# Product-key loop: indices converted on another engine, one-hot of the right factor in its own buffer

**Profiler page.** One profiled execution on the slowest core, in us unless ns is written; L12 is line 12 of the kernel. 1 busy time (PEld: TensorE's weight loads), 2 busy tenths in 40 slices (PEclk: granted clock), 3 DMA queues, 4 the chain that ended last, 5 costly groups with the idle time before them and its releaser, 6 DMA issues. The chain is left out here.

```text
span 2710.6 us, 64808 instructions; the slowest of 8 cores (2703.4 to 2710.6 us)
## 1 busy us (share of the span) xinstructions
PE 2308.7 (85%) x25320; PEld 1688.0 (62%) x25320; DVE 2239.4 (83%) x6746; ACT 1596.2 (59%) x2746; POOL 217.4 (8%) x196
## 2 busy tenths in 40 slices
PE   4479999999999999966999875799999989779996
PEld 3167878878888877943565561688878864332323
DVE  7799999999999999638988847999999836659974
ACT  4457767777777777654666432576777751026772
POOL 3300000000000000001433330000000001010000
PEclk7589999999999999988999985999999989878998
DMA  8301000000000000010000033000000010021101
GB/s 229 99 35 68 6 6 6 6 8 6 6 6 6 6 6 4 2 55 0 1 1 1 1 84 120 4 6 6 6 8 4 2 33 1 14 80 38 45 16 45
DMA packets 63680, 72.98 MB, mean 27 GB/s; under 512 B 30928, under 2 KB 55568, under 8 KB 61968
## 3 DMA queue, kind: packets, MB, share of 16 engines
q1 hardware_dynamic: 63376, 68.84, 8.5%
HBM read 49.64 MB, written 19.19 MB: 25 GB/s over the span
## 5 line engine op out<-in xcount | busy, mean ns | idle before, releaser
L592 PEld LDWEIGHTS peer0b_psO<-peer_yTp,peer_keyin 128*128 128x128 f16 x6144 | 365.7, 98 | 36.9 <-issue 0.3
L592 PE MATMUL peer0b_psO<-peer_yTp,peer_keyin 128*128 128x128 f16 x6144 | 386.4, 220 | 0.0
L617 PE MATMUL peer0b_psX<-peer_keyout,peer0b_GP 128*128 128x256 f16 x3072 | 377.1, 273 | 0.0
L617 PEld LDWEIGHTS peer0b_psX<-peer_keyout,peer0b_GP 128*128 128x128 f16 x3072 | 283.2, 98 | 29.6
L717 ACT ACTIVATE peer0b_G<-peer0b_psO 128x512 f32<-128x512 f32 x256 | 153.1, 598 | 147.4 <-PE peer0b_psO L592 147.0
L764 DVE TENSOR_TENSOR peer0b_psO<-peer0b_G,peer0b_A 128x512 f32<-128x512 f32 x256 | 177.7, 694 | 54.3 <-ACT peer0b_G L717 54.1
L701 ACT ACTIVATE peer0b_GP<-peer0b_psO 128x512 f16<-128x512 f32 x256 | 152.4, 595 | 117.2 <-PE peer0b_psO L602 116.1
L631 PE MATMUL peer0b_psA<-peer0b_right,peer0b_left 128*128 128x64 f16 x4096 | 163.7, 195 | 40.3 <-DVE peer0b_right L790 40.3
L592 PEld LDWEIGHTS peer1b_psO<-peer_yTp,peer_keyin 128*128 128x128 f16 x3072 | 182.9, 98 | 17.8
L592 PE MATMUL peer1b_psO<-peer_yTp,peer_keyin 128*128 128x128 f16 x3072 | 193.4, 220 | 0.0
L617 PE MATMUL peer1b_psX<-peer_keyout,peer1b_GP 128*128 128x256 f16 x1536 | 188.4, 273 | 0.0
(11 more groups left out here) (442 smaller groups left out, 4731.4 us busy)
## 6 DMA issues: line engine op xcount, KB each, us to landing
peer_yTp<-yT_scratch SPq DMA_DIRECT2D x48, 128.0 KB, 2.0
all_x<-in_x SPq DMA_DIRECT2D x4, 1024.0 KB, 12.2
peer0a_raw<-in_key_inT SPq DMA_DIRECT2D x16, 256.0 KB, 3.4
yT_scratch<-peer0a_yTh SPq DMA_DIRECT2D x16, 256.0 KB, 3.8
peer0b_G<-in_key_out SPq DMA_DIRECT2D x16, 256.0 KB, 3.1
keys_scratch<-peer_keyin SPq DMA_DIRECT2D x2, 2048.0 KB, 7.9
keys_scratch<-peer_keyout SPq DMA_DIRECT2D x2, 2048.0 KB, 7.3
peer_keyin<-keys_scratch SPq DMA_DIRECT2D x2, 2048.0 KB, 14.3
```

Of the source, the lines that this page charges most:

```text
L592: mm = pe.matmul(bank(t, g)[:, j * P:(j + 1) * P], keyin[:, kp, at:at + P], yTp[:, t % RT, yp, h, :], start=(j == 0 and h == 0 and n == 0) ...
L617: mm = pe.matmul(psX[:, k, 0:D], GP[:, g % RING, gp, j * P:(j + 1) * P], keyout[:, kp, jj * D:(jj + 1) * D], start=(jj == 0 and n == 0), s ...
```

**Old kernel.**

| what | before |
|---|---|
| median of 3 runs | 2720.54 us (2712.79 to 2977.8) |
| profiled execution | 2712.67 us, span of its slowest core 2710.6 us |
| TensorE (PE) busy | 2308.7 us, 85% |
| VectorE (DVE) busy | 2239.4 us, 83% |
| ScalarE (ACT) busy | 1596.2 us, 59% |
| GpSimd (POOL) busy | 217.4 us, 8% |
| from 400 to 900 us, inside the first loop | PE 465.86, DVE 469.85, ACT 354.46 us of 500; granted clock 1.00 |

**Computes.**

```python
s, i = jax.lax.top_k(sim, k)                     # k = 8, over nk = 64, for left and right
ix, iy = (i[0], i[1])
all_scores = (sx[..., :, None] + sy[..., None, :]).reshape(b, n, h, k * k)
all_idx = (ix[..., :, None] * nk + iy[..., None, :]).reshape(b, n, h, k * k)
scores, pk = jax.lax.top_k(all_scores, k)
idx = jnp.take_along_axis(all_idx, pk, axis=-1)
o = jnp.einsum('bnd,bnhkd->bnhk', inputs, key_in[idx])
o = jax.nn.gelu(o, approximate=False) * jax.nn.softmax(scores, axis=-1)
return jnp.einsum('bnhk,bnhkd->bnd', o, key_out[idx])
```

**Patch.** VectorE's conversion of the 32-bit indices to 16-bit floating point becomes two activations on ScalarE, and the left indices are doubled there. The comparison of the right index with 32 is made once into `upper` and once more inside the instruction that writes `cat[:, 0]`; for the second token of a pair the 32 is no longer added to the index but taken from the table that it is compared with, which GpSimd writes once per layer for either half of the partitions. The one-hot of the right factor goes to a buffer of its own, `spot`, from which both parts are multiplied, and the last product has no drain ahead of it.

```diff
-            upper = b.sb("upper", [P, 2, HK], F16)
+            upper = b.sb("upper", [P, HK], F16)
+            iota_right = b.sb("iota_right", [P, 2 * NJ], F16)
+            spot = b.sb("spot", [P, HM, 2 * NJ], F16)
...
+                    pool.wait_ge(consts, 1)
+                    for s in range(2):
+                        pool.iota(iota_right[64 * s:64 * s + 64, :], [[1, 2 * NJ]], base=-NJ * s, channel_multiplier=0,
+                                  allow_small_or_imprecise_dtypes=True).then_inc(consts, 1)
+                    pool.wait_ge(consts, 3)
...
+                            if g == 3 and has(t + 3):
+
+                                act.wait_ge(sim_used, t + 4)
+                                turned = topf[:].rearrange("p k r -> p r k")
+                                act.activation(turned[:, 0:H, :], topi[:, 0:H, :], ACT.Copy, scale=2.0)
+                                act.activation(turned[:, H:2 * H, :], topi[:, H:2 * H, :], ACT.Copy).then_inc(topf_ready, 1)
...
-                            dve.tensor_tensor(cells(right[:, h, 0]), count(NK), row(1, NK), ALU.is_equal)
+                            dve.tensor_tensor(cells(spot[:]), count(iota_right, NK), row(1, NK), ALU.is_equal)
                         elif stage == 2:
                             dve.drain()
-                            dve.tensor_tensor(cells(right[:, h, 1]), cells(right[:, h, 0]), row(3, NK), ALU.mult)
+                            dve.tensor_tensor(cells(right[:, h, 1]), cells(spot[:]), row(3, NK), ALU.mult)
                         else:
-                            dve.drain()
-                            dve.tensor_tensor(cells(right[:, h, 0]), cells(right[:, h, 0]), row(2, NK), ALU.mult
+                            dve.tensor_tensor(cells(right[:, h, 0]), cells(spot[:]), row(2, NK), ALU.mult
                                               ).then_inc(factors_ready, 1)
...
                             dve.drain()
-                            dve.tensor_copy(topf[:].rearrange("p k r -> p r k"), topi[:])
                             for r in range(H):
...
                         elif g == 5:
+                            dve.wait_ge(topf_ready, u + 1)
...
-                            dve.tensor_scalar(upper[:, 0, :], ixy[:, 1, :], float(NJ), None, ALU.is_ge)
-                            dve.tensor_scalar(upper[:, 1, :], ixy[:, 1, :], float(NJ), 1.0, ALU.is_ge, ALU.subtract)
+                            dve.tensor_scalar(upper[:], ixy[:, 1, :], float(NJ), None, ALU.is_ge)
...
-                            dve.scalar_tensor_tensor(out=cat[:, 0, :, :], in0=twice(ixy[:, 0, :]), scalar=2.0,
-                                                     in1=twice(upper[:, 0, :]), op0=ALU.mult, op1=ALU.add)
-                            dve.scalar_tensor_tensor(out=cat[:, 1, :, :], in0=upper[:], scalar=-float(NJ),
+                            dve.scalar_tensor_tensor(out=cat[:, 0, :, :], in0=twice(ixy[:, 1, :]), scalar=float(NJ),
+                                                     in1=twice(ixy[:, 0, :]), op0=ALU.is_ge, op1=ALU.add)
+                            dve.scalar_tensor_tensor(out=cat[:, 1, :, :], in0=twice(upper[:]), scalar=-float(NJ),
                                                      in1=twice(ixy[:, 1, :]), op0=ALU.mult, op1=ALU.add)
```

More of the change, by code:

```diff
@@ L501, in peer_ffn @@
             high_ready, rest_ready, parts_ready = b.sem("high_ready"), b.sem("rest_ready"), b.sem("parts_ready")
-            neg_ready = b.sem("neg_ready")
+            neg_ready, topf_ready = b.sem("neg_ready"), b.sem("topf_ready")
             consts = b.sem("consts")
@@ L772, in cells, with count @@
                             return ap.rearrange("p m (c r) -> p m c r", r=RUN)
-                        def count(width):
-                            return (iota128[:, 0:width].rearrange("p (c r) -> p c r", r=RUN).unsqueeze(1)
+                        def count(table, width):
+                            return (table[:].rearrange("p (c r) -> p c r", r=RUN).unsqueeze(1)
                                     .broadcast_to([P, HM, width // RUN, RUN]))
@@ L781, in factors @@
                             wait_count(dve, built, NG * (u - 1) + (NG // 2) * (h + 1))
-                            dve.tensor_tensor(cells(left[:, h]), count(P), row(0, P), ALU.is_equal)
+                            dve.tensor_tensor(cells(left[:, h]), count(iota128, P), row(0, P), ALU.is_equal)
                         elif stage == 1:
-                            dve.tensor_tensor(cells(right[:, h, 0]), count(NK), row(1, NK), ALU.is_equal)
+                            dve.tensor_tensor(cells(spot[:]), count(iota_right, NK), row(1, NK), ALU.is_equal)
                         elif stage == 2:
                             dve.drain()
-                            dve.tensor_tensor(cells(right[:, h, 1]), cells(right[:, h, 0]), row(3, NK), ALU.mult)
+                            dve.tensor_tensor(cells(right[:, h, 1]), cells(spot[:]), row(3, NK), ALU.mult)
                         else:
-                            dve.drain()
-                            dve.tensor_tensor(cells(right[:, h, 0]), cells(right[:, h, 0]), row(2, NK), ALU.mult
+                            dve.tensor_tensor(cells(right[:, h, 0]), cells(spot[:]), row(2, NK), ALU.mult
                                               ).then_inc(factors_ready, 1)
@@ L900, in _ @@
                     dve.tensor_scalar(neg_ident[:], ident16[:], -1.0, None, ALU.mult).then_inc(neg_ready, 1)
-                    dve.wait_ge(consts, 1)
+                    dve.wait_ge(consts, 3)
                     run(dve, step)
```

**Outcome.** The kernel now needs 0.64% less time.

| what | before | after |
|---|---|---|
| ratio of the times | 1 | 0.9936, 95% interval 0.9908 to 0.9964 |
| profiled execution | 2712.67 us | 2702.15 us |
| VectorE busy | 2239.4 us | 2215.6 us |
| ScalarE busy | 1596.2 us | 1624.2 us |
| TensorE busy | 2308.7 us | 2308.1 us |

The kernel became about 17 us faster (0.64% of 2712.67 us); the interval leaves 10 to 25 us. The medians of all runs, 2729.61 us before and 2708.03 us after, also hold runs in which one die had a lower clock; the ratio leaves those out.

A forecast was written before the change was run, and what follows sets the result against it. It took TensorE and VectorE to set the token loop's tile in turns; 48 tiles x 0.32 us (cast and one drain) = 15 us off earlier times of 2713 to 2720 us gave 2702 us, range 2688 to 2717.

The forecast's parts named there:

- Which savings count: Token loop, mid-tile: TensorE waits 0.95 us once a tile for the last right factor, so 0.32 us saved ahead counts.
- Who sets the tile: Token loop of the two product-key layers: TensorE and VectorE take turns in setting a tile of about 32.5 us.
- The cast: VectorE's index cast, between the Gelu wait and the awaited right factor: holds the engine only 0.15 us, though listed with 0.44.
- The drain: VectorE, ahead of the second half's last product: without it the right factor overlaps the maxima's tail, saving 0.15 to 0.2 us.
- The end of the tile: VectorE already waits 0.16 us for the Gelu there, so savings at that place become a longer wait.
- the second comparison: VectorE's comparison with 32 at the tile's end: its removal saves 0.17 us, which becomes a longer Gelu wait.
- the other drain: VectorE, ahead of the first half's last product: its removal only lengthens the wait for the Gelu; no size given.
- ScalarE: right that it fits: ScalarE takes two 64-element activations, 0.26 us each, where it had waited 0.83 us, so they should fit.
- the strongest way to a slower kernel: ScalarE's two activations delay the low-part copy; TensorE gets its banks 0.5 us later per tile, giving 2730 us.
- The sum: Token loops, 32 and 16 tiles: 48 x 0.32 = 15 us gained, giving 2702 us.

**Why the prediction was right.**

**Main cause.** The change made the kernel about 17 us faster (ratio 0.9936, 0.9908 to 0.9964) because it takes 0.32 us off a full tile of the token loop (32.49 to 32.17 us), in the one stretch of VectorE's work that TensorE waits for: from VectorE's last wait for the Gelu to the right factor of the tile's second half, without which TensorE cannot build the next weights. Two things left that stretch, the cast of the indices and one drain: with it the factor started 0.07 us after the listed end of the instruction ahead, the maxima over the 64 sums, and without it 0.09 us before that end. Putting only these two things back, while the new buffer and the new table stayed, brought the full tile to 32.49 us again and took 13.8 of the 16.5 us that the two loops had gained. Putting back what else was removed from VectorE, 0.25 us per tile, left the full tile at 32.17 us and took 1.0 us.

**Which savings count: right.** The prediction said that TensorE waits once a tile for the right factor, 0.95 us, so that a smaller saving ahead of it passes through whole. The wait fell to 0.59 us. With the drain alone back it was 0.78 us and the loops 7.7 us longer, and with the drain and the cast back it was 0.91 us.

**Who sets the tile: incomplete.** The prediction had TensorE and VectorE taking turns. At the end of a tile it is ScalarE that both wait for. In the changed kernel it works from 599.10 to 606.69 us with no idle time listed, two loads of function tables of 1.28 us each among it; TensorE waits 1.5 us in each tile for a copy at the end of that stretch, before the change and after it, and VectorE's wait for the Gelu ends in the same stretch. The change does not touch this, so the forecast did not suffer. What a shorter stretch of ScalarE would bring was not tried.

**The cast: right.** It was taken at 0.15 us, the time from its start to the next instruction's, and not at its listed 0.44 us. With the cast alone back a full tile was 0.13 us longer and the loops 6.0 us. The Trainium skill, Perfetto Trace Analysis, section Optimizing Scalar/DVE Operations, says of the fixed overhead of a VectorE instruction that its profiled latency is about twice the time for which the engine is busy, since the write acknowledgement overlaps the next instruction. The trace agrees that the end of a listed length overlaps the next instruction; the whole listed length of this cast was three times what it cost (0.44 against 0.13 to 0.15 us).

**The drain: right.** Estimated at 0.15 to 0.2 us, it cost 0.19 us per full tile when it alone was put back: 0.16 us in the step from the start of the maxima to that of the factor, and a factor listed 0.02 us longer.

**The end of the tile: right.** The prediction held that the second comparison and the other drain only lengthen the wait for the Gelu. They save 0.25 us of VectorE per tile, 12 us over 47 tiles if all of it counted. In a full tile nothing came through: with them undone alone VectorE's wait for the Gelu was 0.17 instead of 0.42 us and the tile still 32.17 us, and with them left alone the tile was 32.49 us. Undone alone they cost 1.0 us in all, in the first three tiles of each loop, where it fills. Left alone, with the new buffer and the new table, they brought 2.7 us: 0.9 us in those first tiles, and 1.7 us because eight full tiles of the kernel before had been longer than the others, five of them with idle gaps of VectorE that have no listed cause. Whether the change has to do with where such gaps fall was not tried. The Trainium skill, Perfetto Trace Analysis, section Identifying the Most-Contended Engine, tells one to optimize the engine with the highest occupancy first. The trace agrees only in part: VectorE had it, 470 of 500 us in the loop, yet the place within the tile decided whether its saved time counted.

**ScalarE: right that it fits.** Two activations had been taken at 0.26 us each. From the start of ScalarE's copy of the high part of the product to the end of its copy of the weights A, between which they stand, it was 1.08 us before (623.20 to 624.28) and 1.68 us after (619.22 to 620.90), so the pair costs 0.60 us of ScalarE, a little more than the 0.52 us of the sum. It was paid out of a wait: the idle time ahead of the copy of the low part, which gives TensorE its bank back, fell from 0.83 to 0.26 us, so that the copy did not come too late, which had been the strongest way to a slower kernel. With the cast back and the activations gone a full tile was longer by the cast's time and showed no gain from the freed ScalarE.

**The sum: right for a full tile, in part luck as a whole.** 48 x 0.32 = 15 us were forecast and 16.5 us were measured in the loops. The 0.32 us came true, but in 38 full tiles and not in 48: 12.2 us. The first three tiles of the two loops gave 2.6 us, and the eight long tiles of the kernel before 1.7 us, which the sum did not know of; the last tile and a half of each loop took the same time in all kernels. That the profiled execution took 2702.15 us, where 2702 us were forecast, is luck too: between the loops alone one execution differs from another by 10 us and more.

**What to carry to other kernels.**

Engines can take turns in setting the time of a loop, even one that is far from the busiest: here ScalarE, busy for 367 of 500 us, had its stretch of the tile beside VectorE and TensorE, which were over 90% busy. The waits of each for the others say which stretch belongs to which, and a saving counts only in the stretch where another engine waits. Take the price of a short instruction from the distance to the next start in the timeline, not from its listed length. Where untouched stages scatter by more than the change is worth, time the loop in the trace between two of its own instructions, and tile by tile: the sum over a loop mixes full tiles with the first ones and with odd gaps.

**What the runs showed of the hardware that had not been expected.**

An explicit drain of VectorE between two instructions that do not depend on each other is not free: it cost 0.19 us per full tile, more than the cast of 128 elements (0.13 us). Without it the next instruction started 0.09 us before the listed end of the one ahead, with it 0.07 us behind that end.

On ScalarE the activations from 32-bit integers to 16-bit floating point, 64 elements wide, are listed with 0.47 and 0.61 us, where the exponential of 64 elements is listed with 0.257 us; they start only 0.14 us apart, and the copy behind them is listed with 0.89 instead of 0.60 us. Which of the input's type and the strided output makes them so long was not tried.

The granted clock was 1.00 from 400 to 900 us on every core, and the length of the first loop, about 1000 us, agreed within 0.4 us over the eight cores of each of the six kernels.

VectorE had idle gaps of 0.16 to 0.46 us for which the trace lists no cause. From 400 to 900 us they stood ahead of the same instructions on all eight cores of a run, and ahead of others in another kernel. They show once more which stretch counts. Two of 0.17 and 0.29 us between its wait for the Gelu and the right factor made their tiles 32.69 and 32.80 us long instead of 32.49 us. Eight gaps of 0.21 to 0.44 us elsewhere, in full tiles of the first loop of the changed kernel, left all of them at 32.15 to 32.17 us. One of 0.16 us behind the factor, in a tile of 32.62 us of the kernel before, does not fit; its length stays unexplained.
